# Expert-layer steps: two normalisations moved from VectorE to ScalarE, and new places for the pieces of the step

## The diff under test

In the expert steps both normalisations, `(x - mean) * rstd`, go from VectorE's `tensor_scalar` to ScalarE's Identity with a scale and a bias; for that GpSimd also computes `-mean * rstd` (two more small operations for each). Most pieces of the expert step get other slots. GpSimd's pieces come in another order: `resid`, then `yres`, then the copy `hT`, and the reciprocal deviation of norm "r" ahead of the split of q and k. ScalarE gets 88 waits that are already met, each with a nop, ahead of its steps.

```diff
 SLOTS_F = {
-    "last quad": 1, "v": 2, "context back": 2, "x turn": 4, "max turn": 6, "hidden 0": 6, "context turn": 7,
-    "q, k": 10, "hidden 1": 10, "out": 15, "ffn 0": 15, "ffn 1": 15,
-    "context": 1, "x out": 4, "max row": 7, "context out": 7, "even lanes": 8, "odd lanes": 10, "relu 0": 9, "q out": 11,
-    "k out": 13, "relu 1": 13,
-    "last residual": 0, "norm": 3, "vx": 5, "divide": 5, "last join": 6, "last norm": 9, "residual": 15,
-    "sums join": 15,
+    "v": 0, "last quad": 1, "context back": 2, "x turn": 3, "hidden 0": 6, "max turn": 7, "context turn": 7,
+    "q, k": 10, "hidden 1": 10, "out": 12, "ffn 0": 15, "ffn 1": 15,
+    "context": 1, "x out": 3, "max row": 7, "relu 0": 9, "even lanes": 10, "context out": 10, "relu 1": 11,
+    "odd lanes": 12, "q out": 13, "k out": 13,
+    "last residual": 0, "norm": 0, "vx": 1, "last join": 4, "divide": 6, "last norm": 7, "residual": 13,
+    "sums join": 13,
 }
...
-                    if n == "x":
-                        ch.link(g.tensor_tensor(nmr[:], mv[n][:, :, 0], minus[:], ALU.mult))
+                    if n == "x" or n == "f" or n == "r" and f.post == "f":
+                        ch.link(g.tensor_tensor(nmr[n][:], mv[n][:, :, 0], minus[:], ALU.mult))
                         ch.link(g.tensor_tensor(rstd[n][:], veps[n][:], halfc[:], ALU.pow))
-                        g.tensor_tensor(nmr[:], nmr[:], rstd[n][:], ALU.mult).then_inc(s_rstd[n], 1)
+                        g.tensor_tensor(nmr[n][:], nmr[n][:], rstd[n][:], ALU.mult).then_inc(s_rstd[n], 1)
...
+                if f.post == 'f' and not early:
+                    rsqrt("r", w + 1)
...
                 if f.prep:
                     split()
-                if f.post and not early:
+                if f.post == 'a' and not early:
                     rsqrt("r", w + 1)
...
+            for _ in range(88):
+                act.wait_ge(s_c, 32)
+                alone(act)
+
+            def normalise(n, count, src, out, done):
+                act.wait_ge(s_rstd[n], count)
+                for t in range(NT):
+                    last = a.activation(out[:, t], src[:, t], ACT.Identity, bias=nmr[n][:, t:t + 1], scale=rstd[n][:, t:t + 1])
+                last.then_inc(done, 1)
...
+                    if due(f.tail, "last norm", c):
+                        ge(act, s_fin, u - 3 - UA)
+                        normalise("f", u - 2 - UA, x3, xh3, s_xh3)
+                    if f.ffn == 'f' and due(f.ffn, "norm", c):
+                        ge(act, s_xT, z)
+                        ge(act, s_yres, z - UA)
+                        normalise("r", z + 1, x2, xh2, s_xh2)
...
-                            ge(dve, s_yres, z - UA)
-                            normalise("r", z + 1, x2, xh2, s_xh2)
...
-                    if due(f.tail, "last norm", c):
-                        ge(dve, s_fin, v)
-                        normalise("f", v + 1, x3, xh3, s_xh3)
-                        if f.last:
-                            last_output(v, (m + 1) % RING)
+                    if f.last and due(f.tail, "last norm", c):
+                        last_output(u - 3 - UA, (m + 1) % RING)
...
-POOL_A, POOL_F = 44, 38
+POOL_A, POOL_F = 44, 54
```

More of the change, by code:

```diff
@@ L76 @@
     "out": 13, "x turn": 14,
-    "x norm": 0, "context": 1, "max row": 4, "even lanes": 7, "odd lanes": 9, "h out": 7, "context out": 11, "q out": 11,
-    "k out": 12, "x out": 14,
+    "x norm": 0, "context": 1, "max row": 4, "even lanes": 7, "h out": 7, "odd lanes": 9, "context out": 11,
+    "q out": 11, "k out": 12, "x out": 14,
     "vx": 1, "divide": 3, "h sums": 4, "h norm": 6, "norm": 7, "x sums": 12, "residual": 13, "sums": 15,
@@ L261, in program @@
         minus = sb("minus", [P, NT])
-        nmr = sb("nmr", [P, NT])
+        nmr = {n: sb(f"nmr_{n}", [P, NT]) for n in NORMS}
         epsc = sb("epsc", [P, NT])
@@ L567, in body @@
                     rsqrt("f", u - 2 - UA)
-                if f.prep == 'f':
-                    pool.wait_ge(s_xTe, f.pb + 1)
-                    ge(pool, s_vp, p)
+                if f.post == 'f':
+                    pool.wait_ge(s_wp, 32 * (w - UA + 1))
+                    ge(pool, s_xh2, w)
                     alone(pool)
[L572 to L580, removed]
+                    g.tensor_tensor(resid[:], at(h2, f.wb), bc(rows[:, (m + 3) % RING, R_OB - 1]), ALU.add).then_inc(s_resid, 1)
                 if f.ffn == 'f':
@@ L588, in body @@
                     g.tensor_tensor(yres[:], yres[:], bc(nb[:]), ALU.add).then_inc(s_yres, 1)
-                if f.post == 'f':
-                    pool.wait_ge(s_wp, 32 * (w - UA + 1))
-                    ge(pool, s_xh2, w)
+                if f.prep == 'f':
+                    pool.wait_ge(s_xTe, f.pb + 1)
+                    ge(pool, s_vp, p)
                     alone(pool)
-                    g.tensor_tensor(resid[:], at(h2, f.wb), bc(rows[:, (m + 3) % RING, R_OB - 1]), ALU.add).then_inc(s_resid, 1)
+                    g.tensor_copy(hT[:], h2T[:, bass.ds(f.pb, 1)].rearrange("p b s -> p (b s)")).then_inc(s_hTf, 1)
                 early = isinstance(u, int) and u == U
@@ L616, in body @@
                         g.tensor_tensor(y[:], o1[:], at(x, f.tb), ALU.add).then_inc(s_fin, 1)
+                if f.post == 'f' and not early:
+                    rsqrt("r", w + 1)
+                if f.ffn == 'a':
+                    pool.wait_ge(s_xh2, z + 1)
+                    ge(pool, s_xTe, z)
+                    alone(pool)
+                    ch.link(g.tensor_tensor(h2t[:], xh2[:], modrow(f.fb, CB), ALU.mult))
+                    alone(pool)
+                    g.tensor_tensor(h2t[:], h2t[:], modrow(f.fb, SB), ALU.add).then_inc(s_h2, 1)
                 if f.prep == 'a':
@@ L659, in body @@
                             last = a.activation(xh[:, t], x[:, bass.ds(f.pb, 1), t].rearrange("p b d -> p (b d)"), ACT.Identity,
-                                                bias=nmr[:, t:t + 1], scale=rstd["x"][:, t:t + 1])
+                                                bias=nmr["x"][:, t:t + 1], scale=rstd["x"][:, t:t + 1])
                         last.then_inc(s_xh, 1)
@@ L852, in body @@
                             normalise("r", z + 1, at(x, f.fb), xh2, s_xh2)
-                        else:
-                            ge(dve, s_yres, z - UA)
-                            normalise("r", z + 1, x2, xh2, s_xh2)
                     if due(f.stack, "vx", c):
```

## The computation

```python
h = _layernorm(x) * (1 + ca) + sa
x = x + ga * attn_block(h, ...)              # 16 elements: 16 attention layers
h = _layernorm(x) * (1 + cb) + sb
x = x + gb * moe(h)                          # 2 of 4 experts for each element: 32 expert layers

def _encoder_layer(x, iw, ib, ow, ob, l1w, l1b, l2w, l2b, n1w, n1b, n2w, n2b):
    ...                                      # q, k, v; softmax(q k / sqrt(8)) v, 16 heads
    o = o @ ow.T + ob
    x = _layernorm(x + o, n1w, n1b)          # norm "r" of the kernel
    ff = jax.nn.relu(x @ l1w.T + l1b) @ l2w.T + l2b
    return _layernorm(x + ff, n2w, n2b)      # norm "f" of the kernel
```

## Where the time went without the edit

| | before |
|---|---|
| median of 3 runs (lowest to highest), us | 915.13 (913.32 to 915.95) |
| profiled execution, us | 911.6, span 909.5 |
| PE busy, us (share) | 777.7 (86%) |
| DVE busy | 731.8 (80%) |
| ACT busy | 636.5 (70%) |
| POOL busy | 546.5 (60%) |

### Its profile

One profiled execution on the slowest core, in us unless ns is written; L12 is line 12 of the kernel. 1 busy time (PEld: TensorE's weight loads), 2 busy tenths in 40 slices (PEclk: granted clock), 3 DMA queues, 4 the chain that ended last, 5 costly groups with the idle time before them and its releaser, 6 DMA issues.

```text
span 909.5 us, 27216 instructions
## 1 busy us (share of the span) xinstructions
PE 777.7 (86%) x8012; PEld 430.4 (47%) x8012; DVE 731.8 (80%) x1799; ACT 636.5 (70%) x1350; POOL 546.5 (60%) x823
## 2 busy tenths in 40 slices
PE   1368888888778788799999999999999999999984
PEld 0123334434334344356556555556556555565553
DVE  3187999989988878788888888888888888889543
ACT  1214878768768668677777777787787787787761
POOL 4654667767755434346576576577567567665644
PEclk9999999999999999899999999999999999999997
DMA  6934234342334445565665765665665666655120
GB/s 188 321 121 125 84 119 130 108 136 83 116 115 122 126 120 174 148 190 177 199 207 155 206 204 150 213 200 153 209 195 163 204 190 175 195 177 175 47 93 12
DMA packets 189941, 141.54 MB, mean 156 GB/s; under 512 B 9508, under 2 KB 178596, under 8 KB 189876
## 3 DMA queue, kind: packets, MB, share of 16 engines
q1 hardware_dynamic: 187604, 139.43, 50.6%
q10 hardware_dynamic: 2272, 1.31, 0.5%
HBM read 99.50 MB, written 40.42 MB: 154 GB/s over the span
## 4 chain that ended last, share of the span: by engine, by line
POOL 31%; issue 28%; PE 20%; DVE 13%; POOLq 3%; DMA 2%; ACT 2%; SPq 0%; DVEq 0%; ACTq 0%
DVE nmax L843 6%; PE ps_c L946 5%; PE ps_t L972 5%; POOL parts L547 4%; POOL rem L546 4%; PE ps_m L1061 2%; PE ps_f L1076 2%; POOL resid L594 2%; POOL z L603 2%; POOL h2t L587 2%; POOL z L602 2%; POOL rstd_r L540 2%; PE ps_s L976 1%; PE ps_f L1082 1%; POOL nb L584 1%
## 5 line engine op out<-in xcount | busy, mean ns | idle before, releaser
L843 DVE TENSOR_REDUCE nmax<-ps_s 128x2 f32<-128x512 f32 x768 | 504.8, 681 | 79.1 <-PE ps_s L976 76.4
L654 ACT ACTIVATE prob<-ps_t 128x512 f32<-128x512 f32 x768 | 431.7, 601 | 126.9 <-PE ps_t L972 114.1
L972 PE MATMUL ps_t<-qst,kst 64*128 64x256 bf16 x1536 | 268.4, 276 | 51.2 <-DVE nmax L843 43.3
L976 PE MATMUL ps_s<-kst,qst 64*128 64x256 bf16 x1536 | 275.6, 281 | 9.6 <-DVE nmax L843 5.3
L946 PE MATMUL ps_c<-prob,vx 128*32 128x256 f32 x3072 | 210.3, 391 | 0.0
L972 PEld LDWEIGHTS ps_t<-qst,kst 64*128 64x128 bf16 x1536 | 98.1, 94 | 226.8 <-DVE nmax L843 113.0
L946 PEld LDWEIGHTS ps_c<-prob,vx 128*32 128x32 f32 x3072 | 82.9, 110 | 68.5 <-issue 31.4
L976 PEld LDWEIGHTS ps_s<-kst,qst 64*128 64x128 bf16 x1536 | 97.2, 95 | 24.7 <-DVE nmax L843 14.1
L546 POOL TENSOR_TENSOR rem<-qk,parts 128x512 f32<-128x512 f32 x48 | 55.8, 1163 | 66.3 <-ACT parts L712 66.3
L1076 PE MATMUL ps_f<-y1T,wp 128*128 128x256 f32 x256 | 70.6, 399 | 4.6 <-ACT hid L689 3.3
L533 POOL TENSOR_TENSOR veps_f<-mv_f,epsc 128x2 f32<-128x2 f32 x32 | 6.2, 195 | 103.0 <-DVE mv_f L767 103.0
(11 more groups left out here) (134 smaller groups left out, 1134.4 us busy)
## 6 DMA issues: line engine op xcount, KB each, us to landing
qst<-qk_s SPq DMA_DIRECT2D x48, 512.0 KB, 4.2
kst<-qk_s SPq DMA_DIRECT2D x48, 512.0 KB, 5.3
wp<-wp_d SPq DMA_DIRECT2D x32, 579.0 KB, 3.9
qk_s<-parts SPq DMA_DIRECT2D x96, 192.0 KB, 3.3
qk_s<-parts SPq DMA_DIRECT2D x96, 128.0 KB, 3.1
rows<-row_d SPq DMA_DIRECT2D x32, 384.0 KB, 4.6
wq<-wq_d SPq DMA_DIRECT2D x32, 193.0 KB, 2.3
mod<-mod_s SPq DMA_DIRECT2D x16, 384.0 KB, 7.1
```

The source lines that it names most:

```text
L654: a.activation(prob[:, c % 8], ps_t[c % 2][:], ACT.Exp, scale=SCALE).then_inc(s_exp, 1)
L843: ve.tensor_reduce(nmax[:, (m if c >= LAG else m + 1) % 2, :, j], ps_s[c % 2][:].rearrange("p (t k) -> p t k", t=NT), AX.X, ALU.max, negat ...
L972: scored = te.matmul(ps_t[c % 2][:, t * S:(t + 1) * S], kst[m][rows_o, r, t * P:(t + 1) * P], qst[m][rows_o, r], start=True, stop=True)
L976: last = te.matmul(ps_s[c % 2][:, t * S:(t + 1) * S], qst[i][rows_o, r, t * P:(t + 1) * P], kst[i][rows_o, r], start=True, stop=True)
```

## On the chip

The kernel needs nearly the same time, 0.33% more.

The changed kernel takes 918.62 us (median of 6 runs, 916.36 to 918.97) against 914.96 us (913.32 to 915.95) for the kernel before on the same chip: a ratio of 1.0033, 95% interval 1.0017 to 1.0050. It is slower by about 3.7 us. Its profiled execution took 916.4 us with a span of 914.5 us, 5.0 us more than the span before.

The account below looks back on a forecast made before the run. The prediction capped the gain by TensorE's idle time, 3.6 us in 100, or 19 us over some 540 us of expert steps. Three quarters of that, about 15 us, took 915 to 900 us, 8 times in 10 between 884 and 916.

Parts of the forecast that it names:

- a gain per step: Expert steps: normalisations leaving VectorE take 1.75 us off its 14.5 us; if VectorE alone set the step, 32 steps give 56 us.
- 15 us from a cap of 19 us: Expert steps, some 540 us: TensorE's idle 3.6 us in 100 caps the gain at 19 us; three quarters expected.
- GpSimd's 3.3 us of waiting per step: GpSimd in each expert step: 3.3 us of waiting can take its four new small operations.
- the predicted 1.75: VectorE in each expert step: both normalisations leave it, 1.75 us of 14.5 us of work.
- the predicted 1.5: ScalarE in each expert step: four operations add at most some 1.5 us to 13.3 us, hidden in 2.2 us of waiting.
- The wait for the turned context: ScalarE in each expert step: its 0.6 us wait should go, since that piece comes three slots later.
- The 88 met waits: ScalarE at the kernel's start: they fall where it waits for loads and cost nothing.
- The way to the slower side: Expert steps: late ScalarE norm in slot 0 and late `hT` lose 0.4 us in each of 32, giving 928 us; slower: 0.16.

## Afterwards

### Why the prediction was wrong

The prediction gave 900 us, faster, with a range of 884 to 916 us. Measured were 918.6 us against 915.0.

**Main cause.** The expert steps did get shorter, from a mean of 16.86 us to 16.61 us once settled, which gave 4.7 us over 25 steps. But two stretches outside the steady loop lost 8.8 us: 3.7 us in the step where attention hands over to the experts, and 5.1 us in the drain, the steps after the last scores. With GpSimd's modulation of the last attention layer put ahead of the expert norm's reciprocal deviation again, and ScalarE's last norm put behind the relus in the two steps after the last scores, the changed kernel took 908.8 us, 0.9952 of the kernel before (0.9929 to 0.9974), instead of 1.0033. One of the two alone gave 0.9996 and the other 0.9988.

**The step that failed first: only the steady step was costed.** The prediction multiplied a gain per step by the number of steps. It named the start of the kernel and the 88 waits that are already met, but had no term for the one step in which pieces of both kinds of layers meet, nor for the steps in which no scores are left to hide a wait. The two kernels show both. GpSimd's `h2t`, the modulation that the last attention layer feeds to the gate, goes behind the reciprocal deviation of norm r (the norm after attention), whose variance VectorE has only after slot 13 of the step's 16. And ScalarE gets, ahead of the relus, a norm f (the norm after the feed-forward part) that waits for GpSimd. The trace before even had the wait: VectorE's norm f of the last layer but one idled 3.94 us in the drain for `rstd_f`. On VectorE that was free. On ScalarE it stood ahead of the relus of the last layer, which started 17.3 us after the last copy of contexts instead of 12.9; with that norm behind them they started after 14.5 us, and with both norms back on VectorE the whole drain took 29.6 us, against 33.6 with the change and 28.5 before. After a longer idling (2.78 instead of 1.81 us) TensorE's granted clock also fell earlier, to 0.51 instead of 1.00 at 892 to 894 us, and the same matmuls took 2.08 instead of 1.13 us.

**The second: 15 us from a cap of 19 us.** The prediction took TensorE's idle time, 3.6 us in 100, as the cap of the gain, and three quarters of it as won. The loop won a quarter of the cap. What bound the new step was not in the sum: a round through GpSimd. The two reciprocal deviations have two more operations each, and that of norm r now stands between slot 13 of VectorE and the split of q and k. The split then ends just when VectorE casts the row maxima in slot 3, and in the traces that cast never ends before it. With half of a feed-forward matmul left out, 0.8 us less of TensorE's busy time in each step, the step stayed at 16.60 us and the cast went from 228 to 708 ns; with the cast moved two slots later, the same cut gave 16.07 us. With the cast moved and nothing left out the step was 16.53 us and the kernel took 912.2 us (0.9978, 0.9958 to 0.9999). The prediction counted GpSimd's 3.3 us of waiting per step for the variances as room for the new operations. That waiting did not shrink (91.2 against 90.4 us in 450): the room was not between slot 13 and slot 3, where the new operations of norm r and the split have to go.

**Busy time as a cap.** TensorE's busy time rose from 96.4 to 99.3 us in 100 while the step fell by 1.5% and the work stayed the same. The ends of its matmuls are modelled. The Trainium skill, page Perfetto Trace Analysis, section "Summary: the profiler window per engine type", calls the reported end of a TensorE instruction estimated. The trace agrees so far as the share rose with no more work in it. At 99% busy, taking away 0.8 us of its work in each step changed nothing, so the share named it as the bound when it was not yet the one that counted.

**What held.** VectorE was relieved, by 1.3 us a step (86.59 us in 100 at 16.86 us a step, 80.24 at 16.61), somewhat less than the predicted 1.75; neighbouring records of VectorE overlap in the traces, so busy times of single groups add up to more than their part of the engine's. ScalarE's load rose by 0.95 us a step, within the predicted 1.5. The wait for the turned context went from 15.9 us to nothing. The 88 met waits did nothing to the loop: without them the steps were 16.61 us as well. What they do to the total was within the noise (916.4 us, 1.0011 of the kernel before, 1.0000 to 1.0022).

**The way to the slower side.** The prediction saw it in a late norm in slot 0 and a late `hT`, at 0.4 us in each step. Neither happened: the norms have no idle time ahead of them in the loop, and no engine waits for `hT` there. The danger was one of order on GpSimd and ScalarE, as named, but at the two ends, not in each step.

**Still open.** Some 1.1 us of the hand-over and about 2.1 us of the drain remain with both repairs. For the hand-over, a projection of TensorE at the lower clock is seen behind the gate; for the drain, a later norm r, a longer last norm f and the earlier fall of the clock. These are seen in the traces, not tested. What held the old step at 16.86 us was not tested either.

### What to carry to other kernels

When pieces of a software pipeline change places, look up three stretches by themselves: the loop, the step in which two kinds of layers meet, and the drain; a wait that costs nothing on an engine with nothing behind it costs time on an engine that has the last relus behind it. An engine's idle time is room only between its input and its reader: follow the round that a new operation joins, also through an engine that is busy for 73% of the time. And before an engine at 99% is called the bound, take some of its work away: if the step stays, watch which small instruction grew.

### What the hardware showed

Two kinds of VectorE operations with one tensor read from SBUF did not end before the GpSimd operation of 1.16 us that ran beside them: a cast of 32 columns took 708 instead of 172 ns and ended 0.04 us after it, a `tensor_scalar` of 128 columns took 1135 instead of 341 ns on average and ended 0.08 us after it. The reductions, which read PSUM, kept 680 to 683 ns in all of these kernels. A step of exactly 16.60 to 16.61 us in kernels with different amounts of work was the sign that a round, and not an engine's load, set it.
